# A mixture-of-experts bias moved from the expert products to small products with the routing weights

## What was changed

The bias products inside the slots and the dense pairs are removed: the first product of each now opens the bank. Instead each token tile has a vector of 32 coefficients (the softmax weights of its two experts, placed among 8 experts, for four tiles at a time), built in high and low planes stacked to 96 rows, on GpSimd (`stack_coefs`) or VectorE (`coefficients`). TensorE turns them (`turn_coefs`), ScalarE reads them (`read_coefs`), and one product per tile with a table of biases (`bias_product`, two tiles into `ps_m`) gives the bias, which VectorE adds to `acc` (`add_bias`, 8 of 128x512). Four pairs are done in slots 6 to 9, four in the dense part. The first slot of the second group waits until all eight are added; the turn of the coefficients in slot 4 waits for the last projection in `acc`. The table itself is built by GpSimd from a bias replicated through memory. Apart from that, ScalarE's two last scalings of raw expert weights move from the last frame into the next-to-last one.

```diff
--- before.py
+++ after.py
@@ -66,6 +66,9 @@
 NEAR_PIECES = [0, 2, 5, 8, 11]
+PLANES = 3
+COLS = HALF * EXPERTS
+BIAS_PAIRS = [0, 1, 2, 3, 6, 7, 4, 5]
@@ -78,7 +81,7 @@
 SECOND_MODULATION = [1, 2, 6, 7]
-SCALED_FROM = 6
+SCALED_AT = [6, 7, 8, 9, 10, 10, 11, 11]
 FIRST_TURN = 2
...
@@ -152,6 +156,11 @@
     return np.ascontiguousarray(pe.T)
+
+
+def tile_rows():
+
+    return np.ascontiguousarray(np.tile(np.repeat(np.eye(HALF, dtype=np.float32), EXPERTS, axis=0), (PLANES, 1)))
...
@@ -386,8 +396,12 @@
         n_expert_u = tight("n_expert_u", [P, SLOTS1 + 1], U32)
+        coef_at = tight_top[0]
         coef = tight("coef", [P, HALF, EXPERTS])
         coef2 = tight("coef2", [P, HALF, EXPERTS])
+        assert n_cube_at + 4 * 2 * PLANES * COLS <= tight_top[0]
+        stack0 = at("stack0", [P, 2, PLANES, COLS], F32R, n_cube_at)
+        n_picked = at("n_picked", [P, FREE, HALF, EXPERTS], F32, coef_at)
...
@@ -573,12 +592,14 @@
+            sp.wait_ge(bias_in, 32 * KE)
+            sp.dma_start(bias_rows_dram, bias_dram.unsqueeze(0).to_broadcast([PLANES * HALF, EXPERTS, O])).then_inc(bias_in, 16)
             sp.wait_ge(q_mm, NC * B * HEADS)
...
             sp.wait_ge(scattered, 16 * FREE * NT)
-            sp.wait_ge(bias_in, 32 * KE)
-            for row in range(FREE):
-                sp.dma_start(bias_raw[row:row + 1, :], bias_dram.rearrange("x o -> (x o)").unsqueeze(0)).then_inc(bias_in, 16)
+            sp.wait_ge(bias_in, 32 * KE + 16)
+            sp.dma_start(bias_raw[:, 1, :], bias_rows_dram.rearrange("r x o -> (r x) o")).then_inc(bias_in, 16)
+            sp.dma_start(tile_row[:, :], tile_row_dram).then_inc(bias_in, 16)
             sp.wait_ge(t_mm, NS * (B * HEADS - 1))
@@ -771,20 +792,37 @@
-                flat = bias_planes[0:FREE, :, :].rearrange("p x o -> p (x o)")
-                pool.wait_ge(t_mm, NS * (B * HEADS - 1))
-                pool.iota(bias_sign[:, :], pattern=[[0, 8]], base=0, channel_multiplier=1,
-                          allow_small_or_imprecise_dtypes=True).then_inc(bias_step, 1)
-                pool.memset(bias_ones[:, :].bitcast(F32), -1.0).then_inc(bias_set, 1)
-                pool.memset(bias_planes[:, :, :].bitcast(F32), 0.0).then_inc(bias_step, 1)
-                pool.wait_ge(bias_step, KE + 2)
-                pool.wait_ge(bias_in, 32 * KE + 16 * FREE)
-                pool.tensor_scalar(flat, bias_raw[:, :], 1.0, 1.0, ALU.mult, ALU.mult).then_inc(bias_step, 1)
-                pool.wait_ge(bias_step, KE + 3)
-                pool.tensor_scalar(flat, flat.bitcast(F32), bias_sign[:, 0:1], 1.0, ALU.mult,
+                low = slice(2 * COLS, PLANES * COLS)
+                done = KE + 6
+                pool.wait_ge(bias_in, 32 * KE + 48)
+                pool.tensor_tensor(bias_raw[:, 0, :], bias_raw[:, 1, :], mod_rows0[0:PLANES * COLS, 1, :],
                                    ALU.mult).then_inc(bias_step, 1)
-                pool.wait_ge(bias_step, KE + 4)
-                pool.tensor_tensor(flat, flat.bitcast(F32), bias_raw[:, :], ALU.subtract).then_inc(bias_set, 1)
+                pool.wait_ge(bias_step, done)
+                pool.tensor_scalar(bias_cut[:, :, :], bias_raw[:, :, :], 1.0, 1.0, ALU.mult, ALU.mult).then_inc(bias_step, 1)
+                pool.wait_ge(bias_step, done + 1)
+                pool.tensor_tensor(bias_cut[low, :, :], bias_raw[low, :, :], bias_cut[low, :, :].bitcast(F32),
+                                   ALU.subtract).then_inc(bias_step, 1)
+                pool.wait_ge(bias_step, done + 2)
+                for i in range(HALF):
+                    last = pool.tensor_scalar(bias_table[:, :, i, :], bias_cut[:, :, :].bitcast(F32), tile_row[:, i:i + 1], 1.0,
+                                              ALU.mult, ALU.mult)
+                last.then_inc(bias_set, 1)
+
+            def stack_coefs(chosen, weight, n, planes, done):
+
+                scaled = [picks[:, f, 0:n, :] for f in range(FREE)]
+                for f in range(FREE):
+                    pool.tensor_tensor(scaled[f], chosen[:, f, :, :], weight[:, f, :].unsqueeze(2).to_broadcast([P, n, EXPERTS]),
+                                       ALU.mult).then_inc(bias_step, 1)
+                pool.wait_ge(bias_step, done + 2)
+                pool.tensor_tensor(scaled[0], scaled[0], scaled[1], ALU.add).then_inc(bias_step, 1)
+                pool.wait_ge(bias_step, done + 3)
+                sums = scaled[0].rearrange("p (g i) e -> p g (i e)", i=HALF)
+                for v in (0, 2):
+                    pool.tensor_scalar(planes[:, :, v, :], sums, 1.0, 1.0, ALU.mult, ALU.mult).then_inc(bias_step, 1)
+                pool.wait_ge(bias_step, done + 4)
+                pool.tensor_tensor(planes[:, :, 1, :], sums, planes[:, :, 0, :].bitcast(F32),
+                                   ALU.subtract).then_inc(bias_set, 1)
@@ -881,6 +919,9 @@
                 if b == 1 and l + 1 == HEADS:
+                    pool.wait_ge(t_mm, NS * (B * HEADS - 1))
+                    pool.wait_ge(r_dve, FIRST_PICKS + FREE)
+                    stack_coefs(picks, r_weight, NT, stack0, KE)
                     bias_tables()
@@ -949,6 +990,8 @@
                 late_row(d + 1)
+            pool.wait_ge(near["step"], 2 * HALF + 6 + HALF)
+            stack_coefs(near["pick"], near["weight"], HALF, stack1[:, 0:1, :, :], KE + 8)
             for m in range(HALF):
@@ -1338,17 +1381,16 @@
                     pe.wait_ge(late["logits_set"], 1)
+                    pe.wait_ge(y_add, 4 * B * HEADS + len(BIAS_PAIRS))
                 elif s >= 2:
...
                 i = s % SLOT_PLANES
-                nc.tensor.matmul(bank, bias_ones[:, :], bias_planes[:, bass.ds(e, 1), :].rearrange("p x o -> p (x o)"),
-                                 start=True, stop=False)
                 for k in range(KE):
...
                     last = held_late(bank, (slot_hi[i][:, k, :], slot_lo[i][:, k, :]), w,
-                                     False, k == KE - 1, (slot_lo_set, s + 1) if k == 0 else None)
+                                     k == 0, k == KE - 1, (slot_lo_set, s + 1) if k == 0 else None)
                 last.then_inc(slot_mm, 1)
@@ -1373,7 +1415,7 @@
                 if u == HALF:
-                    pe.wait_ge(y_add, 4 * B * HEADS)
+                    pe.wait_ge(y_add, 4 * B * HEADS + NT // 2)
                 for k in range(KE):
@@ -1388,7 +1430,25 @@
                 pe.matmul(kv_bank(3)[:, 0:HALF * EXPERTS], earlier1[:, :], n_both[:, :, :].rearrange("p n e -> p (n e)"),
-                          start=False, stop=True).then_inc(rank_mm, 1)
+                          start=False, stop=True).then_inc(small_mm, 1)
+
+            def turn_coefs(planes, bank):
+
+                for g in range(2):
+                    last = pe.transpose(bank[0:PLANES * COLS, g * P:(g + 1) * P],
+                                        planes[:, g, :, :].rearrange("p v c -> p (v c)").bitcast(F32), ident[:, :])
+                last.then_inc(small_mm, 1)
+
+            def bias_product(o):
+
+                first = 2 * BIAS_PAIRS[o]
+                pe.wait_ge(small_read, 1 if first < NT else 3)
+                pe.wait_ge(y_add, 4 * B * HEADS + o)
+                for i in range(2):
+                    g, k = divmod((first + i) % NT, HALF)
+                    last = nc.tensor.matmul(ps_m[:, i * O:(i + 1) * O], coef_t[:, g * P:(g + 1) * P],
+                                            bias_table[:, first // NT, k, :], start=True, stop=True)
+                last.then_inc(bias_mm, 1)
@@ -1396,18 +1456,16 @@
                     if e2 == 1:
-                        pe.wait_ge(rank_set, 1)
+                        pe.wait_ge(small_read, 2)
                     if e2 == 2:
...
                 pair = slice(2 * e2, 2 * e2 + 2)
-                nc.tensor.matmul(bank, bias_ones[:, :], bias_planes[:, pair, :].rearrange("p x o -> p (x o)"),
-                                 start=True, stop=False)
                 for k in range(KE):
                     w = [t[:, k, pair, :].rearrange("p x o -> p (x o)") for t in (we_hi, we_lo)]
-                    last = held_late(bank, (h2_hi[d % 2][:, k, :], h2_lo[d % 2][:, k, :]), w, False, k == KE - 1,
+                    last = held_late(bank, (h2_hi[d % 2][:, k, :], h2_lo[d % 2][:, k, :]), w, k == 0, k == KE - 1,
                                      (h2_lo_set, d + 1) if e2 == 0 and k == 0 else None)
@@ -1427,6 +1485,12 @@
                     late_step(turn_after[s])
+                if s == 4:
+                    pe.wait_ge(bias_set, 2)
+                    pe.wait_ge(y_add, 4 * B * HEADS)
+                    turn_coefs(stack0, ps_m)
+                if 6 <= s < 10:
+                    bias_product(s - 6)
                 if s == 13:
@@ -1437,6 +1501,12 @@
                     experts(d, e2)
+                    if d == 0 and e2 == 1:
+                        pe.wait_ge(bias_set, 3)
+                        pe.wait_ge(coef_set, 2)
+                        turn_coefs(stack1, ps_o)
```

(83 more changed lines are left out.)

## The program it belongs to

```python
h = _layernorm(x, axis=-1) * (1 + cb) + sb
xf = h.reshape(B * S, D)                       # 2048 tokens, 256 wide
top_vals, top_idx = jax.lax.top_k(xf @ gate_w.T, 2)
w = softmax(top_vals)
y_all = einsum('td,eod->teo', xf, expert_w) + expert_b[None, :, :]   # 8 experts
y_sel = take_along_axis(y_all, top_idx[:, :, None], axis=1)
out = x + gb * sum(y_sel * w[:, :, None], axis=1)
```

## Where the time went without the edit

| what | value |
|---|---|
| median of 3 runs | 881.23 us (880.32 to 881.36) |
| the profiled execution: its own time, its span | 881.81 us, 879.9 us |
| TensorE (PE) busy | 864.8 us, 98% |
| VectorE (DVE) busy | 740.2 us, 84% |
| ScalarE (ACT) busy | 545.2 us, 62% |
| GpSimd (POOL) busy | 321.5 us, 37% |
| chain of work that ended last, by engine | PE 91%, DVE 4%, DMA 1%, ACT 1%, issue 1%, POOL 1% |
| granted TensorE clock | 0.997 |

### Its profile

The page is one execution under the profiler, slowest core; times in us unless marked ns, Lnnn a source line. Parts: engine busy times, 40 slices in busy tenths (PEclk is TensorE's granted clock), DMA queues, the critical chain, the costliest instruction groups (busy, mean ns, idle before and its releaser), DMA issues.

```text
span 879.9 us, 17029 instructions
## 1 busy us (share of the span) xinstructions
PE 864.8 (98%) x5431; PEld 772.6 (88%) x5431; DVE 740.2 (84%) x1686; ACT 545.2 (62%) x1254; POOL 321.5 (37%) x392
## 2 busy tenths in 40 slices
PE   8999999999999999999999999999999999999997
PEld 7888888888888888888888989999888888889996
DVE  6878888888888888878878889888888989878677
ACT  5686666666666666664566666666666666675452
POOL 2744122222222222131534444444422222586473
PEclk9999999999999999999999999999999999999999
DMA  7000900000000000310000000000000000442485
GB/s 267 4 12 14 282 19 13 13 12 12 12 12 12 12 12 13 101 15 6 1 26 13 14 13 13 13 13 13 13 13 12 2 13 13 151 149 80 145 251 169
DMA packets 41361, 43.36 MB, mean 49 GB/s; under 512 B 7264, under 2 KB 38526, under 8 KB 41214
## 3 DMA queue, kind: packets, MB, share of 16 engines
q1 hardware_dynamic: 38936, 36.22, 13.3%
q0 software_dynamic: 2304, 6.29, 2.4%
q10 hardware_dynamic: 56, 0.02, 0.0%
HBM read 32.29 MB, written 15.21 MB: 54 GB/s over the span
## 4 chain that ended last, share of the span: by engine, by line
PE 91%; DVE 4%; DMA 1%; ACT 1%; issue 1%; POOL 1%; POOLq 0%; SPq 0%; ACTq 0%
PE ps_t L1094 13%; PE ps_s L978 8%; PE ps_s L982 8%; PE ps_s L979 8%; PE ps_o L970 7%; PE ps_o L974 7%; PE ps_o L971 7%; PE ps_m L978 4%; PE ps_m L982 4%; PE ps_m L979 4%; PE ps_m L970 3%; PE ps_m L974 3%; PE ps_m L971 3%; PE ps_o L1104 1%; PE ps_t L978 1%
## 5 line engine op out<-in xcount | busy, mean ns | idle before, releaser
L1450 ACT ACTIVATE pt_hi<-ps_t 128x512 fp32r<-128x512 f32 (+2 forms) x320 | 170.9, 534 | 121.4 <-PE ps_t L1094 120.7
L1500 ACT ACTIVATE probs<-ps_s,neg_max 128x128 f32<-128x128 f32 (+7 forms) x256 | 189.9, 742 | 80.0 <-DVE neg_max L1905 77.2
L1914 DVE TENSOR_TENSOR pt_lo<-ps_t,pt_hi 128x512 fp32r<-128x512 f32 (+2 forms) x320 | 192.2, 601 | 13.9 <-ACT pt_hi L1450 10.1
L1905 DVE TENSOR_REDUCE neg_max<-ps_s 128x1 f32<-128x128 f32 (+7 forms) x256 | 192.3, 751 | 3.7
L730 POOL TENSOR_TENSOR q_lo<-raw,q_hi 128x512 fp32r<-128x512 f32 x60 | 77.3, 1289 | 309.7 <-ACT q_hi L1450 309.7
L1094 PE MATMUL ps_t<-ident,probs 128*128 128x128 f32 x1152 | 188.6, 272 | 0.9 <-DVE pt_lo L1914 0.9
L1094 PEld LDWEIGHTS ps_t<-ident,probs 128*128 128x128 f32 x1152 | 141.8, 141 | 20.6 <-DVE pt_lo L1914 4.9
L978 PE MATMUL ps_s<-k_hi,q_hi 128*128 128x512 f32 (+2 forms) x354 | 148.5, 419 | 2.4 <-ACT probs L1500 2.4
L1952 DVE SCALAR_TENSOR_TENSOR acc<-ps_m,rsum,acc 128x256 f32<-128x256 f32 x256 | 111.3, 476 | 15.8 <-PE ps_m L982 15.2
L982 PE MATMUL ps_s<-k_hi,q_lo 128*128 128x512 f32 (+2 forms) x354 | 123.4, 348 | 0.0
L1899 DVE TENSOR_TENSOR ps_s<-ps_s,mask 128x128 f32<-128x128 f32 x256 | 75.4, 295 | 56.9 <-PE ps_s L982 49.4
(11 more groups left out here) (341 smaller groups left out, 1717.0 us busy)
## 6 DMA issues: line engine op xcount, KB each, us to landing
slot_out_dram<-y_slot SPq DMA_DIRECT2D x38, 128.0 KB, 2.2
wq_raw<-in_L_attn_wq_dram SPq DMA_DIRECT2D x32, 128.0 KB, 2.3
wo_raw<-in_L_attn_wo_dram SPq DMA_DIRECT2D x32, 128.0 KB, 2.0
wkv_raw<-in_L_attn_wkv_dram SPq DMA_DIRECT2D x2, 1024.0 KB, 7.0
acc<-in_L_attn_x_dram SPq DMA_DIRECT2D x2, 1024.0 KB, 16.5
we_raw<-in_L_ffn_expert_w_dram SPq DMA_DIRECT2D x1, 2048.0 KB, 8.5
slot_rows<-slot_rows_dram SPq DMA_DIRECT2D x2, 1024.0 KB, 7.7
slot_rows_dram<-in_L_attn_x_dram SPq DMA_DIRECT2D x1, 1920.0 KB, 16.2
```

What stands on the lines that cost most here:

```text
L1450: return nc.scalar.activation(dst, src, ACT.Copy, scale=scale)
L1500: nc.scalar.activation(probs[par][:, prob_offset(i):prob_offset(i) + w], ps_s[:, i % 2, col:col + w], ACT.Exp, bias=neg_max[:, par, i:i + ...
L1905: nc.vector.tensor_reduce(neg_max[:, par, i:i + 1], ps_s[:, i % 2, col:col + w], AXIS_X, ALU.max, negate=True).then_inc(max_set, 1)
L1914: nc.vector.tensor_tensor(pt_lo[:, q % PT, lo:CH], ps_t[:, q % 2, lo:CH], pt_hi[:, q % PT, lo:CH].bitcast(F32), ALU.subtract).then_inc(pt_ ...
```

## A guess before measuring

TensorE was taken to bound the expert stage: -3.7 (its work) + 5.9 (waits) + 0.4 (wait for a GpSimd row) - 0.6 (moved scaling) = +2.0 us, 1.4 kept, giving 882.6 us, range 878.0 to 885.3 us.

## On the chip

The kernel now needs 0.84% more time.

| | before | after |
|---|---|---|
| median of all runs | 881.44 us (880.32 to 882.30, 8 runs) | 888.93 us (887.67 to 890.19, 7 runs) |
| ratio to before | | 1.0084 (1.0072 to 1.0095) |
| profiled execution: time, span | 881.81 us, 879.9 us | 889.73 us, 888.0 us |

A forecast was written before the change was run, and what follows sets the result against it.

The forecast's parts named there:

- the mechanism of the waits: Expert stage: TensorE waits for VectorE's in-order additions through one bank, ps_m; 5.9 us over slots and dense part.
- the gain set against the waits: Before the last slot's store: 6.2 us of bias products removed, 2.5 us of work added, so 3.7 us less TensorE work.
- the clock: TensorE's granted clock: the prediction has no term for it.
- the moved scalings: Last frame: moving the scaling takes one piece of 0.61 us off the chain, counted as -0.6 us.
- the added work: Expert stage: 16 products of 0.12 us and four turns on TensorE, 2.5 us by estimate.
- the turn's wait: Slot 4: the turn of the coefficients waits for the projection added at 807.14 us, about 0.7 us.
- the row: Before slot 2: 0.4 us of the saving only lengthens a wait for a row from GpSimd.
- The discount: Whole sum: 1.4 us kept of the computed +2.0 us, as some of the waits will overlap.
- The prediction's rival: Expert stage: VectorE's additions ready in time, 3.7 and 0.6 us gained, end near 877 us; faster by over 0.2% 0.27.

## Review

### Why the prediction was wrong

The prediction gave 882.6 us (878.0 to 885.3), slower by 1.4 us at the likeliest, and the time was 888.93 us, slower by 7.5. The direction was right, and so was the mechanism of the waits. Three other steps failed: the gain set against the waits, the clock, which was not in the sum, and the moved scalings, of which a row was misread.

**The main cause.** TensorE waits for VectorE's additions of the bias. The pairs of bias products share the bank `ps_m`, each waits until VectorE, in program order, has added the one before, and the first slot of the second group waits for all eight. With the same products and additions kept, but the first four spread over every other slot, two banks used in the dense part and the two scalings put back, the kernel took 881.89 us: 7.0 of the 7.5 us were order and waits, with the clock they bring down. Spreading alone gave 885.81 us, two banks alone 885.80 us. Leaving the products and additions out gave 880.10 us.

The forecast of +2.0 us, split over the stretches and rounded, stands beside the two profiled executions as follows (their spans differ by 8.1 us). The share of the clock is an estimate from kernels that did the same work in the same stretch at full clock.

| stretch | forecast, us | measured, us |
|---|---|---|
| ahead of 762 us | 0 | -0.9 |
| from there to the first slot, with the last frame | -0.6 | +2.2, of it 1.6 the clock |
| 23 slots | +2.0 | +4.9, of it 1.2 the clock |
| 7 dense pairs | +2.5 | +4.3 |
| 15 slots | -1.8 | -1.3 |
| behind the last slot | 0 | -1.1 |

**The waits were sized well.** In the slots TensorE was to wait for the projection's addition before it turns the coefficients, and then for the addition of each bias pair before the next. Forecast were 0.7, 1.2, 0.8 and 0.4 us; in the trace it stood 0.57, 1.04, 0.91 and 0.57 us. For the last bias pair and the first slot behind the dense part, 1.5 and 1.3 us were forecast; in the trace 1.66 and 1.28 us. Together 5.9 us forecast, 6.0 us measured. A wait adds somewhat more to the chain than the time that TensorE stands: products overlap, and behind the one at 848.11 us the next could have started 0.23 us later, at 848.34 us, so the wait of 1.66 us, until 850.16 us, took 1.82. Over the six waits that makes about 7 us, by estimate. The Trainium skill says in "PSUM — Partial Sum Buffer", section "Summary: rules for kernel authors", that reading a bank while products run wants another bank, with semaphores that guard it by bank; the trace agrees, in that with one bank a product into `ps_m` started only 0.14 us after the addition that read it had ended (815.04 to 815.18 us), and two banks took both dense waits away.

**The step that failed is the gain set against them.** The prediction took off 6.2 us for 45 removed products, at the 0.12 and 0.23 us that each adds to the chain, as if TensorE could use all of it, and was left with a gain of 3.7 us once the added work was paid. The kernel without any wait for an addition of the bias, its scalings put back, shows that it is not there: by the forecast's terms it had to be 3.3 us faster than the kernel before, and it was 0.6 us slower (881.89 against 881.32 us). That is 3.9 us, the largest miss. Part of it went into other waits of the slots, which had grown (for `h` from 0.4 to 1.0 us, for the ranks from 0.2 to 0.8 us). In the second group of slots the distance from one slot to the next only fell from 1.075 us (851.37 to 853.52 us, two slots, before) to 1.015 us (862.20 to 864.23 us, after), by 0.06 us and not 0.12. The next limit there is ScalarE, which must empty the bank of two slots before. ScalarE's and TensorE's timelines of the kernel before, then of the one after:

```profile
854.06 0.38 ACT L1629 ACTIVATE y_slot<-ps_m 128x256 f32<-128x256 f32 x1
854.58 0.38 PE L1346 MATMUL ps_m<-bias_planes,bias_ones 128*128 x1
```

```profile
861.68 0.38 ACT L1699 ACTIVATE y_slot<-ps_m 128x256 f32<-128x256 f32 x1
862.20 0.38 PE L1021 MATMUL ps_m<-we_hi,slot_hi 128*128 x1
```

The product starts 0.14 us after the read of its bank has ended, in the kernel after (862.06 us) and already in the kernel before (854.44 us), so the limit could be read there. No run changed ScalarE's part to test it. The 15 slots gave 1.28 us back instead of 1.8, and with the waits ahead of them gone only 0.54 us. And with no bias products or additions at all the 23 slots still took 32.10 us against 32.27 us before, although 23 times 0.12 = 2.8 us of products had gone: the turn's wait and work (0.57 + 0.23 us), waits for `h`, the ranks and a row from GpSimd, and the slower pitch took it; in part of these slots, too, the product starts 0.14 us after ScalarE's read (811.86 to 812.00 us). For the turn's wait and the row the prediction had allowed 0.7 and 0.4 us, for the rest nothing.

**New gaps beside the waits.** In the dense part a gap of 0.62 us follows the turn of the coefficients; in the kernels with one part undone it is 0.6 to 0.9 us, also without bias products. It was not in the sum; what TensorE's sequencer does in it was not tried.

**The clock was missing from the sum.** The granted clock fell to 0.50 of full for 3.4 us in the last frame and for 3.4 us in the slots, after TensorE had stood still for 1.81 us in the first case and for 1.04, 0.91 and 0.57 us in the second. The first spell cost about 1.6 us: the last frame's stretch took 38.57 us with it and 36.96 or 36.97 us in four kernels with the moved scalings and no spell there. The second cost about 1.2 us: the same 23 slots took 35.93 us at full clock. They differ between executions: of nine of the change, three had a mean clock of 0.998 and times of 887.45 to 887.82 us, one 0.997 and 888.93 us, five 0.994 and 888.90 to 890.19 us. The median of 888.93 us thus lies about 1.3 us above those with the fuller clock, and more than 6 us of the loss are there without it. The Trainium skill gives the two levels in "TensorE: Matmul & The Clock Gate", section "What's actually happening", as 1.2 and 2.4 GHz; the trace agrees with a distance of 0.21 us between products of 256 columns at the one and 0.12 us at the other.

**The moved scalings had the wrong sign.** The prediction took 0.6 us off because it took a scaling on the chain, at 777.41 us, for one that the change moves. It is the fifth of the eight and stays where it is, in the next-to-last frame. The two that move stood at 780.27 and 781.72 us, behind the copy `pt_hi` of the last frame's first step. ScalarE's timeline before:

```profile
778.69 0.59 ACT L1450 ACTIVATE pt_hi<-ps_t 128x512 fp32r<-128x512 f32 x1
...
780.27 0.72 ACT L1685 ACTIVATE we_raw<-we_raw,modt 128x512 f32<-128x512 f32 x1
```

ScalarE works in order, and the change puts both ahead of that copy: it starts at 779.03 us where it had started at 778.69 us, although ScalarE had been 0.88 us earlier than before at 768.21 us, and TensorE stands 1.81 us instead of 1.60. At full clock the last frame became 0.6 us longer (36.96 against 36.37 us) where 0.6 us shorter was forecast. The move alone, in the kernel before, made 882.54 us, 0.17% slower (0.07 to 0.27%). Of the change's 7.5 us it is the smaller part; putting the scalings back gave 0.7 us, which lies within the spread.

**The discount was unfounded.** Of a computed +2.0 us only 1.4 were kept, as some waits would overlap. They did not: each wait delays the turn of the next slot, and the next wait starts from there. The prediction's rival, that VectorE would be ready in time and the kernel end near 877 us, did not hold either; the nearest to it is the kernel without the products and additions, and it reached 880.10 us, with GpSimd's gathers on the chain.

What stays open: what decides whether the clock falls in a given execution. A gap of 1.8 us went without a fall in the kernel with only the scalings moved, in the one with the products spread, in the one with two banks and in the one without the products. Open too is why the store of the last slot's result took 2.95 us before and 1.71 us after, which the prediction had not counted and which is what shortened the end.

### What to carry to other kernels

Work that goes from TensorE through one bank to another engine and back is priced by the round trip in both engines' program order, not by its busy time: write down when the reader will get to it, and give it two banks or every other step before counting a gain. A removed product is worth only the distance to the next limit of its stage (here ScalarE's read of the bank, 0.06 of 0.12 us per slot), which is read from who frees the bank. An operation moved earlier on an engine that works in order is put in front of everything behind it: look at what that is. And before a row of the chain is taken off, count which of several like operations it is, as here the row belonged to one that stayed.

### What the runs showed of the hardware that was not expected

A spell at half clock moved rather than vanished: the change had one of 3.4 us in the last frame and one of 3.4 us in the slots, the same kernel with the scalings put back had none in the first place and one of 6.8 us (815.4 to 822.2 us) in the second. With gaps as long in the last frame, other kernels kept the full clock. A spell cost less than half its length where waits stood in it: the 23 slots took 37.91 us with 6.8 us at half clock and 35.93 us with none. GpSimd issues a gather or scatter about every 1.25 us (0.95 us busy, 0.30 us between); in the kernel without bias products 24 of them in a row, from 825.8 to 856.3 us, stood on the chain that ended last. By that chain a further saving on TensorE behind the routing would hardly have shown; no run tested it.
